# Smaller first transfers in another order, and the first keys ahead of the low-rank products

### Which function is being tuned?

```python
# layer 0: token shift, low-rank mixes, recurrence
xn = _ln(x, ln1_w, ln1_b)
sx = _token_shift(xn, state[:, i1])
xxx = jnp.tanh((xn + sx * maa_x) @ maa_w1).reshape(b, l, 5, 1, EXTRA_MAA)
xxx = jnp.matmul(xxx, maa_w2).reshape(b, l, 5, E)
x5 = xn[:, :, None] + sx[:, :, None] * (maa_stack + xxx)
w = jnp.exp(-jnp.exp(time_decay + jnp.tanh(x5[:, :, 1] @ decay_w1) @ decay_w2))
r, k, v = x5[:, :, 3] @ Wr.T, x5[:, :, 0] @ Wk.T, x5[:, :, 2] @ Wv.T
g = jax.nn.silu(x5[:, :, 4] @ Wg.T)
_, outs = jax.lax.scan(step, s0, (r, k, v, w))
...
# layer 3, twice: kv_in is the context
kh = (kv_in @ wk + bk).reshape(b, t, H, K)
vh = (kv_in @ wv + bv).reshape(b, t, H, K)
```

### What does the change do?

SyncE's load of the low-rank weights is split into the first columns and the rest, and the load of the first keys and values likewise; both first pieces come ahead of the second ones, and the load of the value rows comes later, the second key and value weights earlier. Four dummy matmuls go. The first half of the first keys comes ahead of the low-rank input on TensorE. On VectorE the context's statistics come behind the fourth of the five mixes instead of ahead of the token shift, and the step `gate` of `a` comes between scans. On GpSimd the first mix and the load `d` come ahead of the two steps of `k`.

```diff
-STAY_WARM_PRODUCTS = 4
+KEYS = 2 * C * 128
+W1_COLUMNS = C * MIX * 32
...
     "tensor":
-        "aaaaakaakkaaaaaakaarairekkrkkrkererrrkkrkkrkerkskskkfkhfkkhfekhkffhfhhkfhkfhbbkkkkkkkbkkkkkkkbkkbkbbb"
+        "aaakakaaakkaaaaaaarkakrekrikrerererrekrkkkrkrkskskkfhkfkhkfkkhffhhfhkfhkfhbbkkkkkkbkkkkkkkkkbkkbkbbb"
...
     "scalar":
-        "aaaaaaaakakiaesaekekssskfehkfhewfhexfhwkxbkxwbkbbbxwbwkxfhwxfkhxkfwhwkfhxwqxlqwpxlvwqpxvwkqlxwqlpwqv"
+        "aaaaaakaaaeaikeaeksekssskfhekfhfxhwfehkbwkxxbkwbbbxwbxkfwhwwxkfhkwfhxkxfhxwqwlqwpxvlqpwxqlvqwplkxvwp"
...
     "vector":
-        "aaaeaaaaeaakarrrrrrrrrrkrrrrrrrrskasfkhffhhffhfhhkfhkbbbkbkbbbfkhfhfhkfhfkhkfhfhkllpllpvvlplplvplvlp"
+        "aaaaaaaaeeaakrrrrrrrrrrrrarrkrrrrskskfhffhhffkhhfhfhkbbbkbkbbbfkhffhhkfhkfhkfhfhlklpllvplpvlplvlpvpl"
...
     "gpsimd":
-        "akkedaaarrrrerrrrsswewxwxwxxbbwwxxxwwllxwxwxwxwwxwwxxxwxwxllwxwxwwxwxwxwwxxxxwllwx",
+        "aadkkaearrrrerrrrsswexwxwxxwxbbwwwxwxllxwxwxwwxwxwxwxwxxwxllwwxxwxwxwwxwwxxxwxllwx",
...
             load(c_in, (cin, ct))
-            load(lora_in, (lora_sb, lora))
+
+            load(keys0_in, (kv_ring[:, 0, :KEYS], kvw[0][:, :KEYS]))
+            load(w1_in, (lora_sb[:, :W1_COLUMNS], lora[:, :W1_COLUMNS]))
+            load(kv_in[0], (kv_ring[:, 0, KEYS:], kvw[0][:, KEYS:]))
+            load(lora_in, (lora_sb[:, W1_COLUMNS:], lora[:, W1_COLUMNS:]))
+            load_kv(1)
+            load(wkv_in, (wsq_a[:, 1:3], sq[:, 1:3]))
             load(vrow_in, (vrow, vrows))
-            load_kv(0)
-            load(wkv_in, (wsq_a[:, 1:3], sq[:, 1:3]))
             load(wr_in, (wsq_a[:, 0:1], sq[:, 0:1]))
             load(s0_in, *((s0[:, c], s0_dram[:, c]) for c in HALVES))
-            load_kv(1)
             load(wg_in, (wsq_a[:, 3:4], sq[:, 3:4]))
             load_vrow(0)
...
-                yield "stay warm"
-                for _ in range(STAY_WARM_PRODUCTS):
-                    mm(ps[:, KB, 0:T], idle[:, 0:P], idle[:])
                 yield "lora in"
-                pe.wait_ge(lora_in, 16)
+                pe.wait_ge(w1_in, 16)
...
                     if i == 0:
+                        pe.wait_ge(lora_in, 16)
                         pe.wait_ge(AA.sem, AA.at("th"))
...
                         if hd == 0:
-                            pe.wait_ge(kv_in[m % KV_RING], 16 * (m // KV_RING + 1))
+                            if m == 0:
+                                pe.wait_ge(keys0_in, 16)
+                            else:
+                                pe.wait_ge(kv_in[m % KV_RING], 16 * (m // KV_RING + 1))
...
-                        if h == 0 and m >= 1:
+                        if m == 0:
+                            pe.wait_ge(kv_in[0], 16)
+                        elif h == 0:
                             pe.wait_ge(s["v_read"], m)
```

More of the change, by code:

```diff
@@ L85 @@
     "tensor":
-        "aaaaakaakkaaaaaakaarairekkrkkrererrrkkrkkrkerkskskkfkhfkkhfekhkffhfhhkfhkfhbbkkkkkkkbkkkkkkkbkkbkbbb"
-        "kfhkkkkfhfhkkkkkkkkkfkkkhkfhkkkkfkhkkqkklqkkplvqoplvqoqlpqvlpqlvpolvqpovlpovpovookkkkkfkhkkqkklqkkqp"
-        "lvlqoplvqopqlvplqpvolpvqovlpovpovoolfhlllllllllllll",
+        "aaakakaaakkaaaaaaarkakrekrikrerererrekrkkkrkrkskskkfhkfkhkfkkhffhhfhkfhkfhbbkkkkkkbkkkkkkkkkbkkbkbbb"
+        "kfkhkkkkfkhfhkkkkkkkkkfkkhfhkkkfkhkkqkklqkkplvqopqlvqlpolavpqolvqpovlpqovlpovkpkkvookkkkfkhkqklqkkpl"
+        "vqopqlvqlopqlvplqvpolvqpovlpovopvoolfhlllllllllllll",
     "scalar":
-        "aaaaaaaakakiaesaekekssskfehkfhewfhexfhwkxbkxwbkbbbxwbwkxfhwxfkhxkfwhwkfhxwqxlqwpxlvwqpxvwkqlxwqlpwqv"
-        "plqvwpxllvpqxvlpxvpwxvwxkwfhxwqwxlqxwpqvwlqkxplvwqlpxqwlvpqlvpwxplvqxvlpvpxwvxxfhwllll",
+        "aaaaaakaaaeaikeaeksekssskfhekfhfxhwfehkbwkxxbkwbbbxwbxkfwhwwxkfhkwfhxkxfhxwqwlqwpxvlqpwxqlvqwplkxvwp"
+        "qlxlvqpwxvplwqvxplvpwxvwxkfhwxqxlqwpxlvwqxwpqklvwqlpxqwvplqvpwlvxplqvpxlvxpwvxxfhwllll",
     "vector":
-        "aaaeaaaaeaakarrrrrrrrrrkrrrrrrrrskasfkhffhhffhfhhkfhkbbbkbkbbbfkhfhfhkfhfkhkfhfhkllpllpvvlplplvplvlp"
-        "kvplvpvvlfhfhlklpllvlppvlplkpvlpvlpvlvpvvlfhfhllll",
+        "aaaaaaaaeeaakrrrrrrrrrrrrarrkrrrrskskfhffhhffkhhfhfhkbbbkbkbbbfkhffhhkfhkfhkfhfhlklpllvplpvlplvlpvpl"
+        "vpklvpvvlfhfhkllpllpvlpvlpklvplvlpvpvlpvvlfhfhllll",
     "gpsimd":
-        "akkedaaarrrrerrrrsswewxwxwxxbbwwxxxwwllxwxwxwxwwxwwxxxwxwxllwxwxwwxwxwxwwxxxxwllwx",
+        "aadkkaearrrrerrrrsswexwxwxxwxbbwwwxwxllxwxwxwwxwxwxwxwxxwxllwwxxwxwxwwxwwxxxwxllwx",
 }
@@ L318, in program @@
         mixed_values = ps[:, CB:CB + 2, 0:T].rearrange("p t (hd q) -> p t hd q", hd=2)
-        x_in, c_in, cols_in, rest_in, lora_in, wkv_in, wr_in, wg_in, wa_in, s0_in, spread_in, mask_in, wb_in, brow_in = (sem(n + "_loaded") for n in (
-            "x", "ctx", "first_constants", "other_constants", "lora", "weights_k_v", "weights_r", "weights_g", "weights_a", "states", "spread", "mask", "weights_b", "rows"))
+        x_in, c_in, cols_in, rest_in, w1_in, keys0_in, lora_in, wkv_in, wr_in, wg_in, wa_in, s0_in, spread_in, mask_in, wb_in, brow_in = (sem(n + "_loaded") for n in (
+            "x", "ctx", "first_constants", "other_constants", "lora_w1", "keys_0", "lora", "weights_k_v", "weights_r", "weights_g", "weights_a", "states", "spread", "mask", "weights_b", "rows"))
         kv_in = [sem(f"kv_weights_loaded_{i}") for i in range(KV_RING)]
```

### Where does the old version spend its time?

How to read it: one execution, slowest core, us unless ns; L and a number is a source line. 1 busy time by engine, 2 the same in 40 slices (tenths; PEclk the granted TensorE clock), 3 DMA queues, 4 the chain that set the end, 5 groups by cost and what they waited for, 6 DMA issues and landing times.

```text
span 224.5 us, 5548 instructions; the slowest of 8 cores (222.8 to 224.5 us)
## 1 busy us (share of the span) xinstructions
PE 209.4 (93%) x2147; PEld 179.2 (80%) x2147; DVE 133.9 (60%) x301; ACT 122.1 (54%) x276; POOL 99.5 (44%) x94
## 2 busy tenths in 40 slices
PE   7689999999999999989989999999899999997995
PEld 6456788678788898769768899989788888986994
DVE  3529579965786595667535457766356567646400
ACT  2311419026154469359477687775776777662820
POOL 4434225940101724675526664439486353335500
PEclk9999999999999999999999999999999999999999
DMA  5996954043465643556205322166423231244001
GB/s 137 276 298 174 354 150 133 11 96 31 109 134 221 182 122 99 108 149 187 96 0 176 107 96 98 19 162 201 140 96 118 93 118 55 93 134 150 3 0 47
DMA packets 11194, 27.92 MB, mean 124 GB/s; under 512 B 2432, under 2 KB 5392, under 8 KB 10912
## 3 DMA queue, kind: packets, MB, share of 16 engines
q1 hardware_dynamic: 11024, 27.04, 42.3%
q0 software_dynamic: 144, 0.52, 0.7%
HBM read 27.28 MB, written 0.28 MB: 123 GB/s over the span
## 4 chain that ended last, share of the span: by engine, by line
PE 54%; DVE 23%; ACT 7%; issue 6%; DVEq 5%; DMA 3%; POOL 1%; SPq 0%; ACTq 0%; POOLq 0%
PE ps L459 50%; DMA second_area<-in_ctx 3%; DVE first_area L1308 3%; DVE st L1234 2%; ACT v_hi L1085 2%; PE ps L910 2%; DVE c_lo L1537 2%; ACT probs L1071 2%; ACT second_area L1085 1%; DVEq L1303 1%; DVE red L1448 1%; PE ps L469 1%; DVE mv L1236 1%; DVE probs L1400 1%; DVE r L1476 1%
## 5 line engine op out<-in xcount | busy, mean ns | idle before, releaser
L1628 POOL TENSOR_TENSOR w_lo<-raw,w_hi 128x512 fp32r<-128x512 f32 x54 | 70.5, 1320 | 67.1 <-ACT w_hi L1209 66.0
L1209 ACT CAST w_hi<-raw 128x512 fp32r<-128x512 f32 x54 | 32.7, 626 | 4.7 <-PE ps L459 2.8
L1147 ACT COPY kT<-ps 128x512 f32<-128x512 f32 x16 | 9.4, 590 | 27.0 <-PE ps L459 27.0
L459 PE MATMUL ps<-first_area 128*128 128x256 f32 (+5 forms) x108 | 21.7, 373 | 1.4 <-DVE first_area L1247 1.4
L459 PEld LDWEIGHTS ps<-first_area 128*128 128x128 f32 (+4 forms) x108 | 15.6, 184 | 6.5 <-issue 4.0
L1537 DVE SCALAR_TENSOR_TENSOR c_lo<-ps,consts_sb,spread 128x256 fp32r<-128x256 f32 x32 | 14.0, 478 | 9.4 <-ACT spread L1195 9.4
L1548 POOL TENSOR_TENSOR rs<-mv,minus_half 128x1 f32<-128x1 f32 x14 | 8.0, 570 | 22.1 <-DVE mv L1238 17.1
L1175 ACT ACTIVATE second_area<-ps,consts_sb 128x256 f32<-128x256 f32 x32 | 13.5, 474 | 5.5 <-PE ps L459 5.5
L1596 POOL TENSOR_TENSOR first_area<-first_area 128x512 f32<-128x512 f32 x8 | 10.2, 1273 | 11.4 <-DVE first_area L1308 11.3
L1195 ACT ACTIVATE spread<-ps,consts_sb 128x256 fp32r<-128x256 f32 x32 | 13.4, 469 | 3.2 <-PE ps L459 3.2
L459 PE MATMUL ps<-v_hi,w_hi 128*128 128x256 f32 x80 | 14.2, 299 | 0.9 <-ACT v_hi L1085 0.8
(11 more groups left out here) (182 smaller groups left out, 464.2 us busy)
## 6 DMA issues: line engine op xcount, KB each, us to landing
raw<-in_qow SPq DMA_DIRECT2D x16, 512.0 KB, 3.6
raw<-in_kvw SPq DMA_DIRECT2D x9, 512.0 KB, 4.7
kv_ring<-in_kvw SPq DMA_DIRECT2D x7, 512.0 KB, 4.8
vb<-value_biases SPq DMA_DIRECT2D x16, 128.0 KB, 4.9
raw<-in_fc SPq DMA_DIRECT2D x4, 512.0 KB, 3.4
second_area<-in_sq SPq DMA_DIRECT2D x1, 1024.0 KB, 9.0
first_area<-in_sq SPq DMA_DIRECT2D x1, 1024.0 KB, 12.2
consts_sb<-in_consts SPq DMA_DIRECT2D x1, 834.0 KB, 6.4
```

Source lines behind the costliest of these rows:

```text
L459: return pe.matmul(out, lhsT, rhs, start=start, stop=stop, **kw)
L1147: act.copy(kT3[:, 2 * m:2 * m + 2, :, 0:L].rearrange("p hd b l -> p (hd b) l"), ps[:, KB, :].rearrange("p (n l) -> p n l", l=L)).then_inc( ...
L1209: act.copy(w_hi[half][:, n % SPLIT_RING], raw_half(n, half)).then_inc(s[f"hi_made_{half}"], 1)
L1628: gp.tensor_tensor(w_lo[half][:, n % SPLIT_RING], raw_half(n, half), w_hi[half][:, n % SPLIT_RING].bitcast(F32), ALU.subtract)\
```

### What were the times without the change?

| | |
|---|---|
| time, median of 3 | 226.59 us (226.19 to 226.65) |
| the profiled execution's own time | 226.26 us |
| its span, slowest core (core 4) | 224.5 us |
| TensorE, VectorE, ScalarE, GpSimd busy | 209.4, 133.9, 122.1, 99.5 us |
| TensorE busy in 0 to 6, 6 to 12, 12 to 18 us | 4.82, 3.31, 5.90 of 6.00 us |
| TensorE busy in 18 to 24, 24 to 30 us | 6.00, 6.00 of 6.00 us |
| TensorE busy in 30 to 45, 45 to 60 us | 14.66, 15.00 of 15.00 us |
| share of the chain that ended last | TensorE 54%, VectorE 23%, ScalarE 7% |
| granted clock of TensorE | full in every slice |

### What happened to the run time?

The edit cost 0.78% of the run time.

The changed kernel takes 227.99 us (median of 4 executions, 227.89 to 228.37) where the kernel before takes 226.39 us (median of 4): a ratio of 1.0078, 95% interval 1.0063 to 1.0092. It is slower by 1.6 us. A ratio with its interval is an estimate over all executions and not exactly the quotient of the two medians. In some executions, whatever the kernel, cores of a die run at a clearly lower clock and the time is 235 us or more; medians and ratios here leave those out. The profiled execution took 228.06 us, and its slowest core, core 0, spans 226.3 us.

What follows compares the result with a forecast made beforehand. TensorE was taken to bound the stretch the change touches. Gains of 0.75 + 1.13 = 1.88 us less 0.3 us for late biases and new order gave 226.59 - 1.88 + 0.3 = 225.0 us, range 223.7 to 227.1.

Steps and rivals of the forecast that it cites:

- I take off 0.3 us for it and the new order: Before the scans: 0.3 us charged for VectorE's first values coming about 1 us late, half hidden in TensorE's queue, plus reordering.
- The two gains: At the start: low-rank products 0.75 us earlier, first keys' 1.13 us replacing dummies; together 1.88 us, expected to reach the end.
- The wait for the value biases: Ahead of the scans: biases near 19 to 20 us, broadcast load near 22.5, VectorE's first values about 1 us late.
- as TensorE stays full behind it: Behind the low-rank input: TensorE, nearly always busy up to 60 us, should carry the 1.88 us gain to the end.
- The strongest way to slower: Before the scans: broadcast load takes 7.5 to 13.2 us, first scan passes 31; about 228 us; chance of any slowdown over 0.2%: 0.19.

### Why was the prediction wrong?

**Main cause: the new order of the steps from the last attentions on, which the prediction priced at next to nothing.** With that order alone put into the kernel before, and nothing of the front changed, it took 228.49 us against 226.79 (ratio 1.0087, 1.0053 to 1.0120), as much as the whole change costs (1.0078). With the front changed and the old order kept behind 117 us, the executions at the full clock took 226.25 to 226.76 us, level with the 226.15 to 226.57 of the kernel before (its median over all executions, 227.26 us, holds falls of single cores' clocks). Over all cores with a mean clock above 0.995 the median span was 223.8 us for the kernel before and 225.6 with the new order alone, in one session; in the other it was 223.9 for the kernel before and 223.5 with the front changed and the old order behind 117 us. The whole change, measured with its own session, had 225.5. So the order costs 1.8 to 2.0 us of a core's span.

The place is the first attention and the norm behind it: 46.4 us before and 48.0 after on every core, with TensorE idle for 3.62 us instead of 1.86 on the slowest. Three key and value steps stand ahead of the attention's last output products, where TensorE has work anyway, and are missing in the norm between the attentions, where it has to wait: its waits there went from 1.04 to 2.46 us, by about the 1.42 us that three such steps take. That these steps are the reason is read from the traces; no run isolates it. Moving the three back on TensorE alone took the waits in the norm down to 1.13 us and yet left the 48.0 us, since TensorE then waited 1.87 us ahead of it, behind a weight cast in ScalarE's new order; which letters of ScalarE's and VectorE's strings do it was not separated.

**Failed step: "I take off 0.3 us for it and the new order".** The prediction gave the late load of the value biases and the whole new order 0.3 us together. It costed only the steps at the front and took all later letters as neutral, without a reason. The later ones cost at least 1.8 us. The rest of the miss lies in front, where a net gain of 1.88 - 0.3 = 1.58 us was forecast: 0.4 us of it was left in the median span of the cores (223.9 to 223.5), and nothing on the slowest core, which makes the kernel's time.

**The two gains, 0.75 us from the earlier token shift and 1.13 us from the first keys in the dummies' place: right in mechanism, and near in size.** In the median of the eight cores the low-rank input started at 10.3 us for 11.2, so 0.9 us earlier, and the first keys ran in the dummies' place (1.10 us at 9.24 on the slowest core). TensorE came to the first product with the values of the recurrence (`v_hi`) at 25.0 us for 26.7 in the median, 1.8 us earlier, partly because its own steps ahead of it changed order.

**The wait for the value biases: seen, its length underrated.** The load was forecast to go out near 22.5 us and to cost 1 us, half of it absorbed by a full TensorE. It went out at 19.8 to 21.6 us and VectorE waited 0.7 to 2.9 us, straight ahead of the scans that bind the next 18 us. The length differs from core to core, and the slowest core pays for the longest: with the old order behind 117 us, the cores that waited 2.3 us or more spanned 223.9 to 224.5 us and those that waited 1.2 us or less 222.3 to 223.1, where the kernel before has a median of 223.9. With the biases made early again on that kernel, the time fell from 227.26 to 226.26 us in the median, and in the executions at the full clock from 226.25 to 226.76 us to 225.69 and 225.83; the median span of the cores at the full clock fell only from 223.5 to 223.3 us. So the late load costs the slowest core about 0.7 us and the median core 0.2. Making the biases early also delays the first mix a little, so neither number is the wait alone.

**Not seen: what comes between the scans.** With the biases early the first scan started 1.1 us earlier on the median core than in the kernel before (28.5 for 29.6 us), but the last one ended only about 0.35 us earlier (46.6 for 46.9): 18.1 us from first to last scan for 17.3. The gate's step of 0.68 us, which now stands among them, is about the difference; it was not moved back by itself. That the gain reaches the end "as TensorE stays full behind it" was wrong here: in the kernel before TensorE was busy for 14.66 of 15.00 us from 30 to 45 us, and yet from 28 to 42 us the chain that ended last goes through VectorE's scans.

**The strongest way to slower was given as 228 us by the late load.** The time of 227.99 us matches that by luck. The slowest core began the first attention at 119.37 us for 119.44, so what came late in front had been paid for there by the front's gains (in the median of the eight cores it began at 118.9 for 118.5), and the 1.6 us were lost behind it.

### What carries over to other kernels?

A static order of issue is one object over all engines: compare it stage by stage over its whole length, and count how many filler steps (work that can be issued almost anywhere) stand ahead of each stretch in which the filled engine has to wait. Here three of them less in such a stretch went with 1.4 us more of waits, and their return on one engine alone gave nothing while the others were arranged for the new place. When a small producer on a side engine moves back, follow its chain (store, load back, first reader) to the engine that binds next, on all cores: the one with the longest landing sets the time. An engine that is busy nearly all the time does not have to be the one that sets a stretch's length; the chain tells.

### What did the runs show of the hardware?

TensorE's clock can fall in the gap where the dummies were. In the changed kernel with some steps of TensorE behind 140 us put back, core 3, windows of 2 us (TensorE's busy time first, the granted clock third from the end):

```profile
6.00:8.00 2.00, 1.13 (x7) 0.54 (x6) 1.07 (x4) 0.66 (x2) 0.89 (x2) 1.00 0.84 217
8.00:10.00 2.00, 0.84 (x6) 0.64 (x5) 0.82 (x2) 1.55 (x6) 0.00 (x0) 0.84 0.95 265
10.00:12.00 2.00, 2.00 (x6) 1.55 (x6) 0.75 (x2) 0.00 (x0) 0.00 (x0) 0.50 1.01 314
```

After 1.13 and 0.84 us of work in 2 us each the clock went from 2.4 to 1.2 GHz (0.50) for a while in which TensorE was fully busy; VectorE's first mix on that core started at 16.3 us, 4.8 us after the low-rank input, where the other cores took 4.2. The Trainium skill, "TensorE: Matmul & The Clock Gate", section "What's actually happening", gives these two levels as the two states of the gate and idleness as what brings the lower one; this trace agrees. The four executions of the changed kernel itself had no such fall (none of 32 core records), so it has no part in the measured 1.6 us. Core records with a mean clock of 0.993 or less were more frequent in the other five kernels with the changed front (26 of 40, 67 of 80, 11 of 32, 11 of 80 and 10 of 64) than in those with the old one (20 of 104, 5 of 32 and 3 of 88). Whether the missing dummies are the reason was not tried by itself.
